# Graph attention layer: tokens only centred before their transposes, rstd applied to the products, and the split of e moved between engines

**Profile.** How to read it: one execution, slowest core, us unless ns; L and a number is a source line. 1 busy time by engine, 2 the same in 40 slices (tenths; PEclk the granted TensorE clock), 3 DMA queues, 4 the chain that set the end, 5 groups by cost and what they waited for, 6 DMA issues and landing times.

```text
span 203.3 us, 4459 instructions
## 1 busy us (share of the span) xinstructions
PE 192.4 (95%) x1563; PEld 189.2 (93%) x1563; DVE 179.6 (88%) x322; ACT 153.8 (76%) x348; POOL 136.9 (67%) x118
## 2 busy tenths in 40 slices
PE   6998698999999999999999999999999999999990
PEld 7888687999999999999999999999999999999990
DVE  2579669856788999999999999999999999999983
ACT  2657679857799996996699769886978797879401
POOL 1461442532579769966986798689859994998570
PEclk9999999999999999999999999999999999999998
DMA  5949985264066646765676568646796675210011
GB/s 165 329 65 162 123 161 112 55 102 107 0 102 110 101 110 103 161 102 109 98 173 111 93 108 165 126 83 124 151 94 115 118 158 109 48 52 3 0 53 52
DMA packets 43485, 21.91 MB, mean 108 GB/s; under 512 B 34620, under 2 KB 39368, under 8 KB 43464
## 3 DMA queue, kind: packets, MB, share of 16 engines
q1 hardware_dynamic: 38656, 13.11, 28.6%
q0 software_dynamic: 4352, 8.39, 28.2%
q10 hardware_dynamic: 456, 0.14, 0.3%
HBM read 19.54 MB, written 2.10 MB: 106 GB/s over the span
## 4 chain that ended last, share of the span: by engine, by line
PE 64%; issue 12%; POOL 10%; DVE 8%; ACT 4%; POOLq 1%; DVEq 0%
PE bank L891 12%; PE bank L893 11%; PE bank L892 11%; PE bank L877 11%; PE bank L878 11%; POOL e_lo L316 6%; PE bank L816 4%; PE bank L769 3%; DVE e_hi L596 2%; POOL xn L297 1%; DVE hnT_lo L563 1%; DVE score L589 1%; ACT hnT_hi L383 1%; POOLq L62 1%; ACT h_hi L389 1%
## 5 line engine op out<-in xcount | busy, mean ns | idle before, releaser
L316 POOL TENSOR_TENSOR e_lo<-score,e_hi 128x512 fp32r<-128x512 f32 x64 | 100.5, 1570 | 44.2 <-DVE e_hi L596 42.9
L891 PE MATMUL bank<-h_hi,e_hi 128*128 128x258 f32 x256 | 73.1, 285 | 0.5 <-POOL e_lo L316 0.4
L893 PE MATMUL bank<-h_hi,e_lo 128*128 128x258 f32 x256 | 72.2, 282 | 0.0
L892 PE MATMUL bank<-h_lo,e_hi 128*128 128x256 f32 x256 | 71.9, 281 | 0.0
L596 DVE CAST e_hi<-score 128x512 fp32r<-128x512 f32 x64 | 68.5, 1071 | 1.9 <-ACT score L414 1.9
L408 ACT ACTIVATE score<-score,own 128x256 f32<-128x256 f32 x128 | 58.4, 507 | 14.9 <-DVE score L589 13.5
L877 PE MATMUL bank<-g_hi,adjT 128*128 128x258 f32 x256 | 64.3, 283 | 1.0 <-ACT g_hi L396 1.0
L878 PE MATMUL bank<-g_lo,adjT 128*128 128x258 f32 x256 | 64.2, 283 | 0.0
L589 DVE SCALAR_TENSOR_TENSOR score<-adj_turned,left_all 128x512 f32<-128x512 bf16 x64 | 57.7, 902 | 0.0
L891 PEld LDWEIGHTS bank<-h_hi,e_hi 128*128 128x128 f32 x256 | 48.3, 188 | 1.5 <-POOL e_lo L316 1.3
L877 PEld LDWEIGHTS bank<-g_hi,adjT 128*128 128x128 f32 x256 | 48.4, 189 | 1.2 <-issue 1.2
(11 more groups left out here) (71 smaller groups left out, 211.5 us busy)
## 6 DMA issues: line engine op xcount, KB each, us to landing
adj_cast<-in_adj_dram POOLq DMA_DIRECT2D x16, 512.0 KB, 6.0
out_dram<-y SPq DMA_DIRECT2D x7, 256.0 KB, 2.4
x_sb<-in_x_dram SPq DMA_DIRECT2D x3, 512.0 KB, 7.0
x_sb<-in_x_dram SPq DMA_DIRECT2D x2, 256.0 KB, 2.9
adj_turned<-adj_cast SPq DMA_TRANSPOSE x32, 2.8
w_sa_sb<-in_L_gnn_W_sa_dram SPq DMA_DIRECT2D x1, 256.0 KB, 4.5
w_cat<-in_L_gnn_W_gcnb_dram SPq DMA_DIRECT2D x1, 256.0 KB, 4.9
out_dram<-y SPq DMA_DIRECT2D x2, 128.0 KB, 1.7
```

Source lines behind the costliest of these rows:

```text
L316: nc.gpsimd.tensor_tensor(e_lo[:, n % RING], score[:, n % SCORE_RING], e_hi[:, n % RING].bitcast(f32), ALU.subtract).then_inc(e_lo_ready, 1)
L891: nc.tensor.matmul(acc[:, 0:SUM], hi, h_hi[:, j, :], start=j == 0, stop=False)
L892: nc.tensor.matmul(acc[:, 0:D], hi, h_lo[:, j, :], start=False, stop=False)
L893: last = nc.tensor.matmul(acc[:, 0:SUM], lo, h_hi[:, j, :], start=False, stop=j == JB - 1)
```

**Old kernel.**

| | before |
|---|---|
| median time | 205.97 us |
| profiled execution: its time, its span | 205.34 us, 203.3 us |
| PE busy over the span | 192.4 us (95%) |
| DVE, ACT, POOL busy over the span | 179.6, 153.8, 136.9 us |
| PE busy from 0 to 40 us, in four stretches of 10 us | 8.47, 9.09, 8.05, 8.97 us |
| PE, DVE, ACT, POOL busy from 80 to 100 us | 20.00, 19.79, 16.41, 16.46 us |
| PE busy from 180 us to the end | 18.14 us |

**Reference program.**

```python
h = jnp.maximum(_layernorm(x, axis=-1), 0.0)
out = x + layer(h, adj, adj, ...)

# layer(x, adj_a, adj_b, ...), where x is h of above
attn_a = sigmoid(concatenate([adj_a @ x, x], axis=1) @ Wa.T + ba)
attn_b = sigmoid(concatenate([adj_b @ x, x], axis=1) @ Wb.T + bb)
h = x @ W_sa
scores = (h @ a_sa[0, :D])[:, None] + (h @ a_sa[0, D:])[None, :]
e = where(adj_a != 0, exp(-leaky_relu(scores, 0.01)), 0.0)
x_a = (e / (sum(e, axis=1, keepdims=True) + 1e-05)) @ h
x_b = adj_b @ (x @ W_gcnb) + b_gcnb
return sigmoid(attn_a * x_a + attn_b * x_b)
```

**Patch.** Tokens are only centred (x minus mean) before the transposes; relu commutes with the positive rstd, so rstd is applied by ScalarE and VectorE as the products leave PSUM. The first group goes in two halves of two blocks with variances of their own. ScalarE writes e_hi with a second exp of the same argument, VectorE subtracts to make e_lo, and GpSimd copies the adjacency. Buffers in PSUM, the order of two loads, the number of filler transposes on TensorE and the hand-made order of the head's lists change with it.

```diff
-    WARM = 24
+    PARTS = [range(0, 2), range(2, 4), range(4, 8), range(8, 12), range(12, 16)]
+    RUNS = [range(0, 2), range(2, 4), range(4, 8), range(8, 16)]
+    WARM = 14
...
             load_x(0)
+            sp.dma_start(w_sa_sb[:, :, :], w_sa.rearrange("(c p) n -> p c n", p=P)).then_inc(w_sa_loaded, 16)
             load_x(1)
-            sp.dma_start(w_sa_sb[:, :, :], w_sa.rearrange("(c p) n -> p c n", p=P)).then_inc(w_sa_loaded, 16)
...
-            def normalise(g, *members):
-                pool.wait_ge(rstd_ready, run_of(g) + 1)
+            def centre_tokens(*blocks):
+                pool.wait_ge(var_ready, run_of(blocks[-1]) + 1)
...
+                for b in blocks:
+                    last = nc.gpsimd.tensor_scalar(xn[:, g % 2, b % GROUP, :], x_sb[:, b, :], mean_var[:, b, 0:1], None,
+                                                   ALU.subtract)
...
-                nc.gpsimd.tensor_tensor(e_lo[:, n % RING], score[:, n % SCORE_RING], e_hi[:, n % RING].bitcast(f32),
-                                        ALU.subtract).then_inc(e_lo_ready, 1)
+                nc.gpsimd.tensor_copy(adjT[:, n % RING], turned(n)).then_inc(adjT_ready, 1)
...
-                    nc.scalar.activation(h_hi[:, j, 0:D], unit_bank(u)[:, 0:D], ACT.Copy).then_inc(unit_hi_taken, 1)
+                    act.wait_ge(rstd_ready, run_of(j) + 1)
+                    nc.scalar.activation(h_hi[:, j, 0:D], unit_bank(u)[:, 0:D], ACT.Identity,
+                                         scale=rstd[:, j:j + 1]).then_inc(unit_hi_taken, 1)
...
-            def exponential(n):
+            def exponentials(n):
                 act.wait_ge(leak_ready, n + 1)
+                if n >= RING:
+                    act.wait_ge(tile_summed, n - RING + 1)
+                nc.scalar.activation(e_hi[:, n % RING], score[:, n % SCORE_RING], ACT.Exp,
+                                     scale=-1.0).then_inc(e_hi_ready, 1)
                 nc.scalar.activation(score[:, n % SCORE_RING], score[:, n % SCORE_RING], ACT.Exp,
                                      scale=-1.0).then_inc(e_ready, 1)
...
-                nc.scalar.activation(adjT[:, n % RING], turned(n), ACT.Copy).then_inc(adjT_ready, 1)
...
-                    nc.vector.tensor_tensor(h_lo[:, j, :], unit_bank(u)[:, 0:D], h_hi[:, j, 0:D].bitcast(f32),
-                                            ALU.subtract).then_inc(unit_lo_taken, 1)
+                    nc.vector.scalar_tensor_tensor(h_lo[:, j, :], unit_bank(u)[:, 0:D], rstd[:, j:j + 1],
+                                                   h_hi[:, j, 0:D].bitcast(f32), ALU.mult,
+                                                   ALU.subtract).then_inc(unit_lo_taken, 1)
...
-            def high_part(n):
+            def low_part(n):
...
-                nc.vector.tensor_copy(e_hi[:, n % RING], score[:, n % SCORE_RING]).then_inc(e_hi_ready, 1)
+                nc.vector.tensor_tensor(e_lo[:, n % RING], score[:, n % SCORE_RING], e_hi[:, n % RING].bitcast(f32),
+                                        ALU.subtract).then_inc(e_lo_ready, 1)
...
             keep_warm(WARM)
-            turn_rows()
             turn_w_sa()
             turn_tokens(0)
+            keep_warm(2)
+            h_products(0, 1)
+            turn_rows()
+            turn_tokens(1)
             head_vectors()
-            keep_warm(WARM // 4)
-            h_products(0, 1, 2, 3)
+            h_products(2, 3)
             g_products(0, 1)
-            turn_tokens(1)
+            turn_tokens(2)
             g_products(2, 3)
             h_products(4)
             spread_left(0)
             h_products(5, 6, 7)
             g_products(4, 5)
-            turn_tokens(2)
+            turn_tokens(3)
             g_products(6, 7)
-            h_products(8, 9, 10, 11)
-            turn_tokens(3)
-            g_products(8, 9)
+            turn_tokens(4)
             sum_tile(0)
-            g_products(10, 11)
+            g_products(8, 9, 10)
             sum_tile(1)
-            g_products(12, 13)
+            g_products(11)
+            h_products(8, 9)
             sum_tile(2)
-            g_products(14, 15)
+            h_products(10, 11)
+            g_products(12)
             sum_tile(3)
+            g_products(13, 14, 15)
+            sum_tile(4)
             h_products(12, 13)
-            sum_tile(4)
+            sum_tile(5)
             h_products(14, 15)
-            sum_tile(5)
```

More of the change, by code:

```diff
@@ L200, in x_load, with part_of, run_of, columns_of @@
             return next(i for i in range(len(X_LOADS)) if b < sum(X_LOADS[:i + 1]))
-        def run_of(g):
-            return min(g, len(RUNS) - 1)
+        def part_of(j):
+            return next(p for p in range(len(PARTS)) if j in PARTS[p])
+        def run_of(j):
+            return next(k for k in range(len(RUNS)) if j in RUNS[k])
+        def columns_of(p):
+            first = PARTS[p].start % GROUP
+            return slice(first * P, (first + len(PARTS[p])) * P)
         def unit(j, g):
-            first = 0 if j // GROUP < GROUPS - 1 else 1
+            first = 0 if j // GROUP < 2 else 1
             return UNITS_A_GROUP * (j // GROUP) + (0 if g == first else GROUP) + j % GROUP
@@ L222, in wait_piece, with count_of @@
             engine.wait_ge(piece_turned[piece(n) % TURN_RING], 16 * RB * (piece(n) // TURN_RING + 1))
-        def part_of(s, rows):
+        def count_of(s, rows):
             return s + (rows[0] if s == LAST else 0)
@@ L289, in load_piece @@
                 pool.dma_start(adj_cast[:, k % CAST_RING], adj_rows[s, :, :, cols_]).then_inc(cast_loaded[k % CAST_RING], 16)
-            def normalise(g, *members):
-                pool.wait_ge(rstd_ready, run_of(g) + 1)
+            def centre_tokens(*blocks):
+                g = blocks[0] // GROUP
+                pool.wait_ge(var_ready, run_of(blocks[-1]) + 1)
                 if g >= 2:
[L294 to L298, removed]
+                    pool.wait_ge(xn_turned, DC * g)
+                for b in blocks:
+                    last = nc.gpsimd.tensor_scalar(xn[:, g % 2, b % GROUP, :], x_sb[:, b, :], mean_var[:, b, 0:1], None,
+                                                   ALU.subtract)
                 last.then_inc(xn_pool_ready, 1)
@@ L368, in standard_deviation, with hidden_hi @@
                 nc.scalar.activation(std[:, tokens], mean_var[:, tokens, 1], ACT.Sqrt, bias=LN_EPS).then_inc(std_ready, 1)
[L370 to L378, removed]
+            def hidden_hi(p):
+                g = PARTS[p].start // GROUP
                 for c in range(DC):
-                    act.wait_ge(xn_turned, g * DC + c + 1)
+                    act.wait_ge(xn_turned, p * DC + c + 1)
                     if g >= 2:
                         act.wait_ge(unit_done, UNITS_A_GROUP * (g - 1))
-                    nc.scalar.activation(hnT_hi[:, g % 2, c, :], hnT_out[c][:, :], ACT.Relu).then_inc(hnT_hi_ready, 1)
+                    nc.scalar.activation(hnT_hi[:, g % 2, c, columns_of(p)], hnT_out[p][c][:, columns_of(p)],
+                                         ACT.Relu).then_inc(hnT_hi_ready, 1)
             def h_high(*blocks):
@@ L394, in g_high @@
                     act.wait_ge(unit_done, u + 1)
-                    nc.scalar.activation(own[:, j, :], unit_bank(u)[:, SELF:CAT], ACT.Copy).then_inc(own_ready, 1)
-                    nc.scalar.activation(g_hi[:, j, :], unit_bank(u)[:, 0:SUM], ACT.Copy).then_inc(unit_hi_taken, 1)
+                    act.wait_ge(rstd_ready, run_of(j) + 1)
+                    nc.scalar.activation(own[:, j, :], unit_bank(u)[:, SELF:CAT], ACT.Identity,
+                                         scale=rstd[:, j:j + 1]).then_inc(own_ready, 1)
+                    nc.scalar.activation(g_hi[:, j, :], unit_bank(u)[:, 0:SUM], ACT.Identity,
+                                         scale=rstd[:, j:j + 1]).then_inc(unit_hi_taken, 1)
             def take_left(g):
@@ L429, in squash @@
                 r = slice(rows[0], rows[-1] + 1)
-                act.wait_ge(mixed_ready, part_of(s, rows) + 1)
+                act.wait_ge(mixed_ready, count_of(s, rows) + 1)
                 if s >= 1:
@@ L464, in _ @@
             g_high(4, 5)
-            hidden_hi(2)
-            g_high(6)
+            hidden_hi(3)
             leak(0)
-            g_high(7)
-            exponential(0)
-            h_high(8)
[L472 to L493, removed]
+            g_high(6, 7)
+            hidden_hi(4)
+            leak(1)
+            exponentials(0)
+            leak(2)
+            exponentials(1)
+            g_high(8)
+            leak(3)
+            g_high(9)
+            exponentials(2)
+            g_high(10, 11)
+            leak(4)
+            h_high(8)
+            exponentials(3)
+            h_high(9, 10)
             leak(5)
+            h_high(11)
+            exponentials(4)
+            g_high(12, 13)
+            leak(6)
             g_high(14)
-            take_adj(4)
+            exponentials(5)
             g_high(15)
-            exponential(5)
```

(130 more changed lines are left out.)

104 lines of the change are left out of this document (49 added, 55 removed).

**Estimate beforehand.** TensorE was taken to set the time, busy for 192.4 of 203.3 us. Fillers 2.0 plus pauses 2.3 minus the hole 1.7 gave 2.6 us, with the loop's end about 2.8 us gained: 203.2 us, range 200.8 to 205.8.

**Effect.** New time over old: 1.0353, so slower.

The changed kernel took 212.71 us (median of 4 runs, 211.64 to 214.35), against 205.73 us of the kernel before beside it. The ratio is 1.0353, with a 95% interval of 1.0315 to 1.0391: 3.5% slower, about 7 us. The ratios here compare only the fast runs of both kernels, and need not be the quotient of the medians. The forecast was 203.2 us, in a range of 200.8 to 205.8.

The account below looks back on a forecast made before the run.

Parts of the forecast that it names:

- 1.7 us as the whole price of the new order: Before the first tile: TensorE idle for two hnT_hi and one hnT_lo after the last transposes, 0.54 + 0.54 + 0.65 us.
- 2.3 us of existing pauses as regained: TensorE's waits: the 1.8 us for the third group's tokens goes, with about half of the 1.0 us for g_hi.
- half of a wait of 1.0 us: TensorE's wait for g_hi: about half of it should go along with the wait for the third group's tokens.
- 2.8 us of fillers: TensorE: ten of 24 opening filler transposes (2.2 us) and four of six later ones (0.6 us) removed; some 2.0 us kept.
- The feared 217 us of a loop bound by VectorE: Loop: VectorE's subtraction takes 0.3 us more than the cast for some 54 tiles, adding up to 14 us; slower overall 0.13.
- the few tenths forecast: At the loop's end: a gain of a few tenths of a us, added to the sum of 2.6 us.

**Why the prediction was wrong.**

The main cause of the 3.5% is the new order of the head: it puts six products, 4.2 us of TensorE's work, behind the first tiles, and TensorE pauses where they had stood. With the order alone put back from the third group on, the kernel took 208.02 us instead of 212.71, 1.0160 times the kernel before instead of 1.0353. That is 1.93% of about 205.3 us, 4.0 of the 7.2 us. Two local moves in TensorE's list alone, three products ahead of the first tile and two ahead of the sixth, brought it to 1.0181.

**The step that failed: 1.7 us as the whole price of the new order.** The forecast priced the new order as one hole before the first tile, 1.7 us for two high parts and a low part of the last transposed tokens. The order cost 4.0 us. The hole itself measured 1.67 us, in part by luck: the first high part began 0.40 us before the transposes ended, and both low parts lay on the path, not one. What the forecast left out is the rest of the new order up to the end of the head: 2.1 us of waiting at its last transposes, 0.6 us inside the first tile, and a stretch at half clock behind the pauses.

**Sooner first tiles are no gain.** TensorE's work in the head is the same in either order, so a tile that starts sooner only changes places with products. What counts is when the head ends: 57.62 us before, 66.54 us changed, 61.62 us with the old order put back. The new order started the first tile 4.1 us sooner than the old one did in the same kernel (34.46 against 38.53 us) and ended the head 4.9 us later. It has the last token transposes directly before the first tile, with nothing for TensorE to do in between; with three products put there, TensorE did not wait before the tile. And it has the last two products directly before the last transposes of the head, which need their low parts: 2.1 us of waiting that the kernel before hid under a tile.

**The other step that failed: 2.3 us of existing pauses as regained.** The forecast had the wait for the third group's tokens go (1.8 us), since GpSimd no longer waits for rstd, and half of a wait of 1.0 us with it. The pauses of TensorE up to the end of the head grew from 5.3 to 14.8 us instead, and the wait for tokens from 1.8 to 6.7 us. GpSimd began the third group no sooner (23.67 against 22.92 us), since it still waits for the means and variances, and its single subtraction took 985 ns where the multiply and add before took 558; it also got 13 of the 16 blocks, where ScalarE and VectorE had taken five before. By the third group's transposes, up to which TensorE's products are the same in both kernels, the changed kernel is 2.5 us late. With the same order and GpSimd centring by multiply and add, that lag was gone in the profiled run (24.24 us against 27.64, and 25.13 before); with the old order and multiply and add it was not (27.25 us), for there TensorE had stood 4.5 us by then in pauses for which the profile names no releaser.

What this wait cost in the end is not settled. With GpSimd centring by multiply and add the kernel took 1.0242 times the kernel before (1.0169 to 1.0315), which touches the 1.0315 to 1.0391 of the change. With all centring on VectorE, 348 ns a block, the wait for tokens vanished, 7.2 us of waiting stood before the first tile, and the time was 211.24 us, hardly less; but there the loads of the adjacency moved too. With the old order and the faster centring together it was 208.28 us, no less than the 208.02 of the old order alone. In the first two of these the pauses came back at a later point: several chains end at the first tile (tokens, adjacency, e), and taking the latest away uncovered another.

**The fillers.** The forecast took 2.8 us of fillers out and hoped to keep 2.0 of them. They left TensorE's busy time (with the other differences 192.4 to 190.6 us), but pauses took most of their place: 1.5 and 0.7 us before the products of the first two halves. When the products ahead of the second group's transposes are done, the changed kernel is some 0.3 us ahead (14.8 against 15.1 us), and the wait for the second group's tokens then takes 2.4 us.

**The split of e.** The loop stayed with TensorE, busy for 20.00 of 20 us, as forecast, and VectorE's subtraction took 967 ns where the cast took 1222. The feared 217 us of a loop bound by VectorE did not come. From the end of the head on, the changed kernel is 2.4 us faster, more than the few tenths forecast. Put alone into the kernel before, the split took 1.4 us more (ratio 1.0067): VectorE's first argument of e took 3.84 us instead of 0.68 beside GpSimd's first copies of the adjacency, and the low parts behind it held up TensorE. The changed kernel did not pay this price: its first argument took 0.68 us, since the copies began only at 32.37 us. The Trainium skill, "SBUF — State Buffer", section "Who interferes with whom", says that a VectorE instruction with two inputs in SBUF contends with a GpSimd instruction that reads SBUF. The argument has two such inputs. It was stretched in two kernels whose copies ran beside it, to 3.84 us with the split alone and to 3.18 us with the old order and the faster centring; but with all centring on VectorE copies ran beside it too, begun 0.03 us after it, and it took 0.69 us. So no run here isolates the cause.

**The ledger.** In the profiled runs the head of the kernel with the old order put back ends 4.0 us later than before, the new order adds 4.9 us, and what follows the head gives 2.4 us back in both: 6.5 us, the difference of the spans. By ratios the change without the new order costs 1.60% and the new order 1.93%, 3.3 and 4.0 us; the intervals are some 0.4 to 0.5% either way, so these are sizes and not exact shares. Within the 3.3 us, centring, halves, fillers, loads and the rstd at the products were not told apart by time.

Part of all these times is TensorE's clock. In the profiled run of the change it fell to 1.2 GHz for 3 us after 8 us in which TensorE was busy for 4.5, which cost some 1.4 us; the profiled run with the old order had no such stretch in its head. But the order's 4.0 us are not the clock's in the main, since runs with a like mean granted clock stand as far apart: 211.95 us at 0.992 against 208.04 at 0.990, and 214.35 at 0.968 against 209.71 at 0.972.

**What to carry to other kernels.**

Where one engine is the bottleneck over the whole span, starting a later stage sooner gains nothing by itself: ask when the stage's fixed amount of that engine's work ends, and what the engine does between each producer and its consumer in the new order. Price every place where work that used to stand between the two has been moved away, not only the first. When several chains end at one point, speeding up the one that the trace names can uncover the next; the remedy that worked here was independent work in front of that point. An engine that is relieved of work runs ahead, so look at what it will then run beside, and at which loads it will then issue sooner. And before a wait is counted as regained, look at when the data behind it are ready: taking away one of two conditions gained nothing where the other came as late.

**What the runs showed of the hardware that was not expected.**

GpSimd's subtraction of a per-partition mean from 128x256 fp32 took 920 ns in the median (985 in the mean); a multiply by 1.0 and an add of the negated mean, with two operations instead of one, took 476 ns in the median, and VectorE did the subtraction in 348 ns.

ScalarE's copy of a product out of PSUM took 381 ns, and 473 ns once rstd was its scale (its function went from Copy to Identity with that). The Trainium skill, "ScalarE: Activation LUTs", section "What ACT_TABLE_LOAD costs", gives about 93 ns for each operand that holds one value per partition; the 92 ns of this trace agree.
